# Attention layer on eight cores: order of scores, fill and values, half a slot's shift of the projections, and projections as two products of 64 array columns

### What is the reference?

```python
x = L0_attn_x                       # [16, 2048, 1024] f32
h = layernorm(x)                    # eps 1e-5
q, k, v = h @ Wq, h @ Wk, h @ Wv    # 16 heads of 64
a = softmax(causal(q @ k.T / 8)) @ v
y = h + concat_heads(a) @ Wo
x = x + layernorm(y, eps=1e-3) * gamma + beta
f = layernorm(x)
x = x + (silu(f @ wg.T) * (f @ wu.T)) @ wd.T   # hidden 3072, int weights / 127
```

### What was edited?

Each projection product of 128 array columns becomes two of 64 columns, at column positions 0 and 64, with the same right-hand side. On TensorE a pair of steps is now scores, scores, fill, values, values (of the pair before), where it was scores, values, values (of two pairs before), scores, fill. VectorE does the masks of a pair ahead of the fill jobs of that pair, where it did them behind. Slot g now projects heads 8 to 15 of its own chunk and heads 0 to 7 of the next, so that ahead of slot 0 only half of chunk 0 is projected, and the weights are loaded half by half. The softmax bias is made in two halves. The normalised rows of chunks 1 to 7 are made on VectorE, where GpSimd did it. The softmax sums' logarithm is taken in place, and the next chunk's values wait for the inverse. The feed-forward weights are loaded in another order and at other points. The initial clearing of semaphores is spread over four engines.

```diff
-QRING = 14
-ARING = 12
+QRING = 8
+ARING = 16
...
-FILL = [(x[:-1], int(x[-1])) for x in """q0 q1 q2 b0 b1 q3 b2 b3 q4 b4 b5 nq0 b6 b7 w0 w1 q5 q6 q7 w2 w3
-k0 nq1 k1 k2 w4 w5 k3 k4 nk0 w6 w7 k5 k6 k7 v0 v1 nk1 v2 v3 v4 v5 v6 v7 t0 t1 t2 t3 s0""".split()]
+
+FILL = [(x[:-1], int(x[-1])) for x in """q4 q5 q6 q7 k4 nq1 b0 b1 k5 b2 b3 k6 b4 b5 k7 b6 b7 v4 nk1 w0 w1
+v5 v6 s1 v7 t0 t1 t2 t3 w2 w3 q0 q1 q2 q3 w4 w5 k0 nq0 k1 k2 k3 w6 w7 v0 nk0 v1 v2 s0 v3""".split()]
...
+LN1_STAT = {("w", 3): (2, 0), ("k", 1): (2, 1), ("q", 5): (1, 2), ("b", 7): (1, 3)}
+LN1_R = {("q", 0): (2, 0), ("k", 2): (2, 1), ("q", 6): (1, 2), ("v", 4): (1, 3)}
...
+LN2_S0 = {("t", 0): 0, ("q", 3): 1, ("k", 2): 2, ("v", 1): 3}
...
-def here(g, kind):
+def chunk_of(g, kind, i):
 
     if kind in ("b", "w"):
-        return 1 <= g <= NCH
+        return g - 1
     if kind == "t":
-        return 0 <= g + 2 < NCH
-    return 0 <= g + 1 < NCH
+        return g + 1
+    if kind in ("q", "k", "v"):
+        return g if i >= 4 else g + 1
+    return g if i == 1 else g + 1
+
+
+def here(g, kind, i):
+
+    return 0 <= chunk_of(g, kind, i) < NCH
+
+
+def normed(g):
+
+    return 1 <= g <= NCH
 
 
 def portions(g):
 
-    items = [(k, i, TICKS[k]) for k, i in FILL if here(g, k) or g >= 6 or (g == 0 and k == "w")]
+    items = [(k, i, TICKS[k]) for k, i in FILL]
...
+            every = list(S) + d_w + d_x0
+
             @blk0.vector
             def _(v0):
-                for sem in list(S) + d_w + d_x0:
+                for sem in every[0::4]:
...
             def project(w_of, rhs_of, lo, hi, bank):
                 for dc in range(lo, hi):
-                    last = pe.matmul(bank[:], w_of(dc), rhs_of(dc), start=(dc == 0), stop=(dc == 7),
-                                     skip_group_check=True)
+                    for h in range(2):
+                        r = slice(64 * h, 64 * h + 64)
+                        last = pe.matmul(bank[r, :], w_of(dc)[:, r], rhs_of(dc), start=(dc == 0),
+                                         stop=(dc == 7), tile_position=(0, 64 * h),
+                                         skip_group_check=True)
                 if hi == 8:
...
                     if i == 0:
                         pe.wait_ge(S.inv, g)
-                    pe.matmul(bank[:], esel(i), inv[:], start=True, stop=True).then_inc(S.fmm, 1)
+                        if g == 1:
+                            pe.wait_ge(S.d_ce, 16)
+                    for h in range(2):
+                        r = slice(64 * h, 64 * h + 64)
+                        last = pe.matmul(bank[r, :], esel(i)[:, r], inv[:], start=True, stop=True,
+                                         tile_position=(0, 64 * h), skip_group_check=True)
...
                 if step == first_step(g):
-                    all_emptied(GROUP_NO[g - 1, "s", 0])
+                    all_emptied(GROUP_NO[g - 1, "v", 3])
+                elif (pr, tau) == (4, 0):
+                    all_emptied(GROUP_NO[g, "v", 7])
...
                     if pr == 0 and g > 0:
-                        pe.wait_ge(S.sln, g)
+                        pe.wait_ge(S.inv, g)
...
-            for g in (-2, -1):
-                for kind, i, lo, hi in PORTIONS[g][0]:
-                    fill(g, kind, i, lo, hi)
+            for kind, i, lo, hi in PORTIONS[-1][0]:
+                fill(-1, kind, i, lo, hi)
             for g in range(NCH):
                 for m, portion in enumerate(PORTIONS[g]):
                     step = first_step(g) + 2 * m
                     scores(step)
-                    if step >= 4:
-                        values(step - 4)
-                        values(step - 3)
                     scores(step + 1)
                     for kind, i, lo, hi in portion:
                         fill(g, kind, i, lo, hi)
-            for t in range(NSTEP - 4, NSTEP):
+                    if step >= 2:
+                        values(step - 2)
+                        values(step - 1)
+            for t in range(NSTEP - 2, NSTEP):
                 values(t)
             for kind, i, lo, hi in PORTIONS[NCH][0]:
                 fill(NCH, kind, i, lo, hi)
...
+            def z_of(c, i):
+                t = 4 * c + i
+                v.wait_ge(S.r1, t + 1)
+                if c > 0:
+                    v.wait_ge(S.fmm, GROUP_NO[c - 2, "t", i])
+                v.tensor_scalar(zb[:, i, :], xbuf(c, i)[:], mv1[t % 4][:, 0:1], r1s[t % 16],
+                                ALU.subtract, ALU.mult).then_inc(S.zd, 1)
...
                         v.wait_ge(S.av, t + 1)
                         v.tensor_copy(an[:, aent(g, pr), :], p4[:]).then_inc(S.anc, 1)
-                if m < NDUO:
-                    g = TILE_OF[2 * m][0]
-                    for kind, i in ended(g, m - first_step(g) // 2):
-                        after(g, kind, i)
                 for t in (2 * m - 2, 2 * m - 1):
                     if 0 <= t < NSTEP:
                         g, pr, tau = TILE_OF[t]
@@ -626,6 +685,10 @@
                             p = pb[t % NPB][:, :, 0:128]
                             v.tensor_tensor(p, p, mask.unsqueeze(1).broadcast_to([128, 2, 128]),
                                             ALU.mult).then_inc(S.mk, 1)
+                if m < NDUO:
+                    g = TILE_OF[2 * m][0]
+                    for kind, i in ended(g, m - first_step(g) // 2):
+                        after(g, kind, i)
             for kind, i in ended(NCH, 0):
                 after(NCH, kind, i)
 
...
+                t = 2 * m - 3
+                if m >= 2 and TILE_OF[t][1:] == (7, ntiles(TILE_OF[t][0]) - 1):
+                    g = TILE_OF[t][0]
+                    a.wait_ge(S.av, t + 1)
+                    a.activation(p5[:], p5[:], ACT.Ln).then_inc(S.sln, 1)
+                    a.wait_ge(S.sln, g + 1)
+                    if g > 0:
+                        a.wait_ge(S.fmm, GROUP_NO[g, "b", 7])
+                    a.activation(inv[:], p5[:], ACT.Exp, scale=-1.0).then_inc(S.inv, 1)
...
+            g_.wait_ge(d_x0[1], 16)
+            for half in range(2):
+                for i in range(4 * half, 4 * half + 4):
+                    g_.dma_start(heads_of(wq, i), dwq[i, :, :]).then_inc(d_w[i], 16)
+                for i in range(4 * half, 4 * half + 4):
+                    g_.dma_start(heads_of(wk, i), dwk[i, :, :]).then_inc(d_w[8 + i], 16)
+                for i in range(4):
+                    g_.dma_start(wv[:, half, 2 * i:2 * i + 2, :].rearrange("p a b -> p (a b)"),
+                                 dwv[4 * half + i, :, :]).then_inc(d_w[16 + 4 * half + i], 16)
+            g_.dma_start(cb[:, 360:1384], dcb[:, 360:1384]).then_inc(S.d_ce, 16)
...
+                    g_.wait_ge(S.fmm, GROUP_NO[6, "v", 3])
+                    for b in range(12):
                         ffn_weight(b)
                 for m in range(len(PORTIONS[g])):
                     for kind, i in ended(g, m):
                         after(g, kind, i)
-            g_.wait_ge(S.av, first_step(7) + 4 * ntiles(7))
-            for b in range(28, 44):
-                ffn_weight(b)
+                        if g == 7 and (kind, i) == ("v", 7):
+                            g_.wait_ge(S.fmm, GROUP_NO[7, "v", 7])
+                            for b in range(12, 28):
+                                ffn_weight(b)
+                    if g == 7 and m == 2 * ntiles(7):
+                        g_.wait_ge(S.av, first_step(7) + 4 * ntiles(7))
```

More of the change, by code:

```diff
@@ L110, in portions @@
     return out
-PORTIONS = {g: portions(g) for g in range(-2, NCH + 1)}
+PORTIONS = {g: portions(g) for g in range(-1, NCH + 1)}
 def ended(g, m):
@@ L123, in on_act @@
     return kind in ("q", "k", "v") and (g < 0 or g % 4 < 2 or (g % 4 == 2 and kind == "v"))
-GROUPS = [(g, k, i) for g in range(-2, NCH + 1) for k, i in FILL if here(g, k)]
+GROUPS = [(g, k, i) for g in range(-1, NCH + 1) for k, i in FILL if here(g, k, i)]
 GROUP_NO = {key: f + 1 for f, key in enumerate(GROUPS)}
@@ L149, in vent, with seq_of, norm_no @@
     return 4 + t if t < 4 else 16 + t
+def seq_of(c, kind, i):
+    return 16 * c + 8 * (i // 4) + (4 if kind == "k" else 0) + i % 4
+def norm_no(c, kind, i):
+    return 4 * c + 2 * i + (1 if kind == "nk" else 0)
+NORMS = sorted(((norm_no(chunk_of(g, k, i), k, i), (g, k, i)) for g, k, i in GROUPS if k in ("nq", "nk")))
 def build_program():
@@ L182, in build_program @@
     qb = at("qb", [128, QRING, 512], BF16, 139264)
[L183 to L194, removed]
+    an = at("an", [128, ARING, 512], BF16, 147456)
+    gam = at("gam", [128, D], F32, 163840)
+    bet = at("bet", [128, D], F32, 167936)
+    xin = at("xin", [128, D], F32, 172032)
+    zb = at("zb", [128, 4, D], BF16, 176128)
+    xr = [at("xr%d" % i, [128, D], F32, 184320 + 4096 * i) for i in range(3)]
+    yb = at("yb", [128, D], F32, 196608)
+    z2b = at("z2b", [128, D], BF16, 200704)
+    pb = [at("pb%d" % i, [128, 2, 512], BF16, 202752 + 2048 * i) for i in range(NPB)]
+    inv = at("inv", [128, 512], BF16, 210944)
```

(169 more changed lines are left out.)

61 lines of the change are left out of this document (23 added, 38 removed).

### What did one profiled run look like?

How to read it: one execution, slowest core, us unless ns; L and a number is a source line. 1 busy time by engine, 2 the same in 40 slices (tenths; PEclk the granted TensorE clock), 3 DMA queues, 4 the chain that set the end, 5 groups by cost and what they waited for, 6 DMA issues and landing times.

```text
span 2365.3 us, 32791 instructions; the slowest of 8 cores (2350.3 to 2365.3 us)
## 1 busy us (share of the span) xinstructions
PE 2086.4 (88%) x11216; PEld 871.3 (37%) x11216; DVE 736.4 (31%) x1268; ACT 873.6 (37%) x1210; POOL 398.5 (17%) x297
## 2 busy tenths in 40 slices
PE   4888888998987888888877399999999999999999
PEld 1333332333332333233222144444444444444444
DVE  2234534434446454451334211211111111111111
ACT  1355565676753456557774111111111111111110
POOL 5432323223223332232022100000000000000000
PEclk9999998999998989999988699999999999999999
DMA  8500211101101111015456502010110102020201
GB/s 179 105 28 19 85 32 41 68 19 41 60 26 65 61 63 46 10 67 85 86 113 106 147 1 90 1 67 23 45 45 29 62 10 81 1 89 1 85 1 45
DMA packets 47965, 131.52 MB, mean 56 GB/s; under 512 B 5312, under 2 KB 5440, under 8 KB 47808
## 3 DMA queue, kind: packets, MB, share of 16 engines
q1 hardware_dynamic: 32688, 101.80, 12.3%
q0 software_dynamic: 15120, 27.62, 7.7%
HBM read 115.07 MB, written 41.94 MB: 66 GB/s over the span
## 4 chain that ended last, share of the span: by engine, by line
PE 80%; DVE 7%; issue 4%; ACT 4%; DMA 3%; POOL 1%; DVEq 0%; ACTq 0%; SPq 0%; POOLq 0%
PE p L306 18%; PE s L446 14%; PE s L452 14%; PE p L464 14%; PE s L375 7%; PE p L396 6%; PE p L401 5%; ACT pb L710 3%; DVE small L478 2%; DVE pb L627 2%; DMA xr<-x 1%; DVE yb L531 1%; DVE an L521 1%; DMA xin<-x 1%; PE p L432 1%
## 5 line engine op out<-in xcount | busy, mean ns | idle before, releaser
L710 ACT ACTIVATE pb<-s,small 128x1024 bf16<-128x1024 f32 (+3 forms) x640 | 602.0, 983 | 406.5 <-PE p L401 396.8
L446 PE MATMUL s<-z2t,fw 128*128 128x512 bf16 x1536 | 364.5, 380 | 11.0 <-ACT z2t L732 11.0
L452 PE MATMUL s<-z2t,fw 128*128 128x512 bf16 x1536 | 363.1, 379 | 0.0
L464 PE MATMUL p<-fw,hb 128*128 128x512 bf16 x1536 | 336.2, 379 | 0.0
L396 PE MATMUL p<-pb,vb 128*64 128x512 bf16 (+3 forms) x1280 | 242.2, 376 | 99.0 <-DVE pb L627 98.7
L747 ACT ACTIVATE sg<-s 128x512 f32<-128x512 f32 x192 | 114.6, 597 | 540.5 <-PE s L446 540.5
L640 DVE TENSOR_TENSOR hb<-sg,s 128x512 bf16<-128x512 f32 x192 | 132.1, 688 | 568.2 <-PE s L452 542.1
L375 PE MATMUL s<-qb,kb 64*128 64x512 bf16 (+3 forms) x1280 | 238.2, 368 | 36.9 <-ACT pb L710 29.8
L401 PE MATMUL p<-pb,cb_s 128*64 128x512 bf16 (+3 forms) x1280 | 231.9, 366 | 0.0
L446 PEld LDWEIGHTS s<-z2t,fw 128*128 128x128 bf16 x1536 | 150.0, 98 | 192.6 <-issue 13.9
L452 PEld LDWEIGHTS s<-z2t,fw 128*128 128x128 bf16 x1536 | 150.4, 98 | 181.7 <-issue 0.8
(11 more groups left out here) (62 smaller groups left out, 1338.7 us busy)
## 6 DMA issues: line engine op xcount, KB each, us to landing
xr<-x SPq DMA_DIRECT2D x35, 512.0 KB, 4.1
x<-xr SPq DMA_DIRECT2D x32, 512.0 KB, 2.7
xf<-x SPq DMA_DIRECT2D x32, 512.0 KB, 3.3
o<-xf SPq DMA_DIRECT2D x32, 512.0 KB, 2.6
xin<-x SPq DMA_DIRECT2D x29, 512.0 KB, 3.3
z<-z2b SPq DMA_DIRECT2D x32, 256.0 KB, 2.4
zi<-z SPq DMA_DIRECT2D x32, 256.0 KB, 3.6
fw<-wg POOLq DMA_DIRECT2D x24, 256.0 KB, 19.8
```

What stands on the lines that cost most here:

```text
L446: last = pe.matmul(gbank[hc % 2], wg[hc][:, 128 * dc:128 * dc + 128], z2t[c % 2][:, dc, :], start=(dc == 0), stop=(dc == 7))
L452: last = pe.matmul(ubank[hc % 2], wu[hc][:, 128 * dc:128 * dc + 128], z2t[c % 2][:, dc, :], start=(dc == 0), stop=(dc == 7))
L464: last = pe.matmul(dbank[j % 2][:], hb[:, hc, 128 * t:128 * t + 128], wd[hc][:, 512 * half:512 * half + 512], start=(hc == 0), stop=(hc == ...
L710: a.activation(pb[step % NPB][:, :, 0:w], spair[step % 2][:, :, 0:w], ACT.Exp, bias=bias[g % 2][:, pr:pr + 1], scale=0.125).then_inc(S.ex, 1)
```

### What were the times without the change?

| | us |
|---|---|
| median of the runs (lowest, highest) | 2403.81 (2379.69, 2595.41) |
| the profiled execution's own time | 2366.87 |
| its span, slowest core (8 cores: 2350.3 to 2365.3) | 2365.3 |
| TensorE products busy | 2086.4 (88%) |
| VectorE busy | 736.4 (31%) |
| ScalarE busy | 873.6 (37%) |
| GpSimd busy | 398.5 (17%) |
| the attention part, start of the span to about | 1340 |

### What happened to the run time?

New time over old: 0.9248, so faster.

| us | before | changed |
|---|---|---|
| median (lowest, highest) | 2391.75 (2369.75, 2595.41) | 2197.05 (2194.59, 2379.94) |
| the profiled execution's span | 2365.3 | 2193.0 |
| start of slot 0 | 97.1 | 63.2 |
| slots 0 to 7 | 1169.2 | 1030.3 |
| end of the slots to the end | 1099.0 | 1099.5 |

The ratio is 0.9248, with a 95% interval of 0.9199 to 0.9298. Medians hold a few disturbed runs, ratios leave them out. The spans differ by 172 us: 34 at the start, 139 in the slots, nothing behind them. A slot's start is the start of its first scores product; the last two lines of the table are the slots' length less TensorE's busy time, and a sum over the records of its clock.

The account below looks back on a forecast made before the run. TensorE was taken to set attention's pace, though not by its columns alone. 2367 - 70 (form) - 75 (mask waits) - 40 (clock) - 20 (start) + 35 (new waits) = 2197, stated as 2205 us, range 2130 to 2290.

Parts of the forecast that it names:

- Mask waits: In attention, values waited 98.7 us in 58 places for VectorE's mask; moving it ahead of the fill jobs saves 75 us.
- the slow clock behind them: After each of 58 mask waits TensorE ran fill slowly, 0.9 us each, 52 us in all; 40 us counted as saved.
- Changes of form: In attention, two changes per pair of steps instead of four: 320 x 2 x 0.11 = 70 us off the path.
- The start: Before slot 0, half the weights are enough to begin and skipped projections come later, partly where there is room: 20 us saved.
- New waits: Later exponentials, the mid-slot barrier, tighter layer norm jobs in the tail and normalisation on VectorE may cost 35 us.
- The way to a slower kernel: In long fill runs, two 64-column products take 0.32 us, not 0.22: 205 us given back, about 2410; slower by over 2%: 0.04.

### Why was the prediction right?

The time forecast was 2205 us, from a sum of 2197, and 2197.05 was measured. The direction and the mechanisms held. That the total came within 8 us was luck: the waits and the clock brought 20 us more than forecast, order and form 42 less, the start 11 less, and the 35 us set aside for new waits did not come as a block. These errors cancelled.

**The main cause is the place of one small job in VectorE's list.** VectorE used to multiply the causal mask into a pair of steps behind the fill jobs of that pair (bank copies, layer norms), while the values on TensorE waited for it. With this edit alone, the kernel before went from 2370 to 2234.8 us, 135 of the 172 us by which the two profiled spans (2365.3 and 2193.0 us) differ. With this part alone put back, the changed kernel went from 2197 to 2354.5 us. The two sizes differ because the parts don't simply add: in the new order a late mask is waited for longer (140 us in total against 98.7), by our reading because values come right behind fill.

Point by point:

- **Mask waits, 75 us, and the slow clock behind them, 40 us: together 115, measured 135.** The waits were sized about right, the clock was not. The edit alone took 80 us of idle time out of the slots (75 forecast) and 55 us of busy time (40 forecast) ; the trace's own figures are 69 and 66, and 11 us of products that it has no record of are counted as work here. TensorE was granted half its speed for 157 us of the slots before, 34 us with the masks first; of the 33 stretches at half speed before, 28 begin during a mask wait or within 2 us of its end. After a wait of 2.45 us, six projection products took 2.40 us instead of 1.47; the prediction priced only the fill behind each wait. Fill ran at half speed for 73 us of the slots, which costs about 37, close to the 40 forecast; scores, values and sums ran so for 68 us more, about 34 of cost that the prediction left out. The Trainium skill, "TensorE: Matmul & The Clock Gate", Part 1, describes a gate that puts the array at 1.2 or 2.4 GHz depending on how busy it has been. The trace agrees: in the profiled executions the granted clock has only the levels 0.5 and 1 (1.2 and 2.4 GHz), and at the wait of 2.45 us named above it fell 0.15 us before the wait ended.
- **Changes of form (of the part of the array that a product uses), 70 us: measured 38 at most.** The price, taken as 0.11 us a change, was about right: it measures 0.10, ten products of 64 columns ran into values with no gap, and changes to or from scores fell from 1187 to 639, 55 us by that price. Two things went wrong in the product. First, 320 pairs with two changes less each were assumed, where only 261 pairs had a projection in them. Second, time saved on TensorE isn't all off the path: with the old order put back TensorE was 51 us busier, but the slots were only 37 us longer and the kernel 38 us slower, since TensorE idles 14 us more with the new order. It then waits more for VectorE's masks (12.6 us against 5.4) and for its copies of finished values (10.8 against 6.4). Added to the masks on the old kernel, order and form brought 28 us (2234.8 to 2206.3). The 64 columns by themselves are worth 20 in the changed kernel: with full-width projections in the new order it took 2217.2 us. The Trainium skill, "TensorEngine Tiling (Array Packing)", Key Properties, says that a change of tiling mode drains TensorE; the trace agrees in that each change costs about 0.10 us, and fill to values in the same mode nothing.
- **The start, 20 us: 9 net.** The step behind it was that half the weights are enough to begin. Slot 0 starts 34 us earlier, and this step is shown for 14 of them: with the weights in the old order slot 0 started at 76.9 us instead of 63.2, and the kernel took 2213.5. The other 20 weren't separated; TensorE has 12 projections less to do there, and starts 14 us sooner. But the work skipped there is done in the slots (21 us), and they took back 24. Without the half-slot shift and what goes with it the kernel took 2206.3 us.
- **New waits, 35 us.** There is no such block. By medians the three parts add to 135 + 28 + 9, about the whole, with the new waits inside them; what was seen of such waits is the 14 us of idle time that the new order brought. The tail didn't grow: both kernels take 1099 us from the last slot's end.
- **The way to a slower kernel, 0.32 us for two products of 64 columns in long runs,** did not come: over all projections at full clock it is 0.216 us in the median, 0.221 in the mean.

It stays open why the old order of loads delays slot 0 by 14 us and not by 20, and what the normalisation on VectorE, the new ring sizes, the spread clearing of semaphores and the new order of the feed-forward loads cost or bring by themselves; none was tried alone. The kernel before with the masks, the order and the 64 columns alone took 2206.3 us, so all the rest together is worth 9 us by medians.

### What carries over to other kernels?

Where an engine that isn't the bottleneck holds a short job that the bottleneck waits for, look at what stands in front of it in the list: masks of half a microsecond each, queued behind other jobs (1.8 us of statistics where we looked), cost this kernel 135 us. With them went 80 us of waiting and 55 us of work at the slow clock, so price the two together, the clock over all that runs at it and not over fill alone. Group products of one form, and where fill stands beside products of 64 columns, give it the same form; but count the changes from the trace, and expect part of the gain back as waits for the next engine.

### What did the runs show of the hardware?

- Two products on 64 array columns each, with the same right-hand side, take 0.216 us in the median (mean 0.221) for 512 columns of moving data at full clock, against 0.216 (mean 0.219) for one product of 128 columns, with twice the number of weight loads.
- A change from one form to another costs about 0.10 us at full clock: from start to start scores to fill takes 0.306 to 0.319 us and values to scores 0.312, fill to values of the same form 0.212.
- The sum of the clock surprised most: 58 mask waits of 98.7 us in total, none over 3.6, went with 157 us at half clock. With 12 mask waits of 8.0 us in total 34 were left.
